# The end of a selective-scan layer: sharing the last products between two engines, and re-ordering the last sum

## The chip, the cores and the metric

The kernel runs on one core of one Trainium2 chip, as one launch. The metric is the device time of that launch in microseconds (us). TensorE (PE) multiplies matrices, VectorE (DVE) and GpSimd (POOL) do elementwise work, ScalarE (ACT) evaluates functions, and SyncE (SP) issues most DMAs. The engines run side by side and wait for each other through counting semaphores. Each engine works through its own instructions in program order.

## The reference

The input x is 2 sequences of 2048 rows of 128 values (float32 throughout). Cut to what matters:

```
def attn(x, ...):                                  # a Mamba layer
    xn = layer_norm(x, ln_g, ln_b)
    u, z = split(xn @ in_proj_w)                   # 256 channels each
    u = silu(depthwise_causal_conv(u, conv_w, conv_b))
    dt, Bm, Cm = split(u @ x_proj_w)               # 8, 16, 16 columns
    delta = softplus(dt @ dt_proj_w + dt_proj_b)
    # h[t] = exp(delta*A) * h[t-1] + delta*Bm*u    per channel, 16 states
    # y[t] = sum over the 16 states of h[t]*Cm[t], plus u*D
    return x + (y * silu(z)) @ out_proj_w

def ffn(x, ...):                                   # a layer of 8 experts
    expert = argmax(x @ centroids.T)
    y = expert_layer_of_that_expert(x)             # layer norm, 128 -> 512 -> 128
    alpha = sigmoid(x . centroids[expert])
    return alpha * y + (1 - alpha) * x

x = x + attn(layernorm(x), ...)
x = x + ffn(layernorm(x), ...)
```

## The kernel before

The program has two blocks, one after the other: `mamba_layer`, then `expert_layer`. No engine begins the second block before every engine has ended the first.

**The Mamba block.** The 4096 rows are worked in `CHUNKS` = 8 chunks of `C` = 512 time steps. Time lies along the free dimension. The 256 channels times 16 states of a chunk make `K` = 32 tiles of 128 partitions x 512 steps, numbered k. A tile holds 32 channels times 4 states. Four neighbouring tiles (`J` = 4) make a group `gr`, and there are 8 groups (`G`) in a chunk. Groups 0 to 3 belong to channel half 0 and groups 4 to 7 to half 1. For each tile k:

- ACT computes `da` = exp(delta*A).
- DVE multiplies `dbu` = w*B (`mul`), then runs the recurrence `h` = scan(da, dbu) (`scan`). It always does two `mul`, then two `scan`.
- POOL first copies the last column of the four tiles of a group into `carry`, the start of the next chunk. Then it multiplies each tile in place by C: `h` = h*C. Each product raises `hc_done`.
- PE adds up the states with `sum_states(f, pair)`. One call waits for the products of two groups (8 tiles) and does 8 matmuls with the 128x32 matrix `gather`. Each of them writes 32 of the 128 output partitions of `y_ps[half]`, which are `DG*q` to `DG*q+DG`. The order is j outside and the group i inside, so that two neighbouring matmuls write two different q:

```
for j in range(J):
    for i in range(2):
        q = 2 * (pair % 2) + i
```

`nsum_done` is raised after the eighth. Then DVE does `gate(f, half)`: `yg` = y_ps * silu(z). `project_out(f)` on PE multiplies `yg` by the output weights and adds the residual `base`, which ACT makes in `base_out`. It does one matmul with `base` and two with `yg` for each of the four 128-row blocks. `x1_out(f)` on ACT writes the result back to `x_all`, which the profile names `x_ext`.

Within the loop the sum of the last two groups and the second gate of a chunk are done in the next chunk, behind other work. In the last chunk (f = 7) there is no next one. After the loop PE does `sum_states(7, 3)` and `project_out(7)`, and DVE does 24 `bn_stats` (the statistics of the blocks 0 to 23 for the second layer, `SCORED` = 24), then `gate(7, 1)`, then 24 `bn_aggr`, which turn the statistics into means and variances. PE in chunk 7 also turns the expert weights over in groups 4 to 7 (`turn`, 128x128 transposes), and ACT copies each out (`turned_out`).

**The expert block.** It starts with the statistics of the last 8 row blocks on DVE, and with their transposes and scores on PE. A routing calculation on DVE follows, then the rows are written out, and 39 tiles are gathered, computed and scattered.

The order of the work is written out by hand. No scheduler is involved.

Of the kernel before, what the change touches and what calls it, by code (L numbers as in the profile page):

```python
# [5 lines left out]
P = 128  # L6
# [7 lines left out]
def mamba_layer(nc, x, in_proj_w, conv_w, conv_b, x_proj_w, dt_proj_w, dt_proj_b, A_log, D, out_proj_w,  # L14
# [19 lines left out]
    J = N // S  # L34
    K = G * J
    DA_RING, H_RING = 8, 16
    UZ = 3
    PAD = TAPS - 1
    EARLY = 2 * CB
    assert DM == P and N == S * J and K % H_RING == 0 and 2 * N + R <= P  # L40

    with ExitStack() as ctx:
# [6 lines left out]
        def sem(name):  # L49
            return ctx.enter_context(nc.semaphore(name))  # L50
# [114 lines left out]
        carry_saved = sem("carry_saved")  # L165
        hc_done = sem("hc_done")
        nsum_done = sem("nsum_done")
        diag_ready = sem("diag_ready")
        yg_done = sem("yg_done")
        op_done = sem("op_done")  # L170
# [42 lines left out]
        def walk(eng, body):  # L213


            body(0, first=True, second=True, finish=False)
            with eng.Fori(1, CHUNKS - 2) as f:
                body(f, first=True, second=True, finish=True)
            body(CHUNKS - 2, first=False, second=True, finish=True)
            body(CHUNKS - 1, first=False, second=False, finish=True)  # L220
# [65 lines left out]
        @block.gpsimd  # L286
        def _(pool):
            g = nc.gpsimd
            g.memset(w_xproj[:, :, :], 0.0)
            g.memset(w_dt[:, :], 0.0).then_inc(zeroed, 1)  # L290
            g.memset(neg_half[:, :], -0.5)
            g.memset(ident[:, :], 0.0)
            g.memset(spread[:, :, :], 0.0)
            g.memset(gather[:, :], 0.0)
            g.memset(carry[:, :, :], 0.0)
            for b in range(B):
                last = g.memset(xn_t[:, b * (PAD + L):b * (PAD + L) + PAD], 0.0)
            last.then_inc(iota_done, 1)
            pool.wait_ge(iota_done, 1)
            g.affine_select(out=ident[:, :], in_=ident[:, :], compare_op=ALU.not_equal, fill=1.0, base=0,  # L300
                            pattern=[[-1, P]], channel_multiplier=1)
            for q in range(Q):
                v = spread[:, q, :].rearrange("p (s d) -> p s d", s=S)
                g.affine_select(out=v, in_=v, compare_op=ALU.not_equal, fill=1.0, base=-DG * q,
                                pattern=[[0, S], [-1, DG]], channel_multiplier=1)
            for st in range(S):
                g.affine_select(out=gather[:, :], in_=gather[:, :], compare_op=ALU.not_equal, fill=1.0, base=-DG * st,
                                pattern=[[-1, DG]], channel_multiplier=1).then_inc(gather_step, 1)
                pool.wait_ge(gather_step, st + 1)
            g.memset(started[:, :], 0.0).then_inc(consts_ready, 1)  # L310

            def inverse_roots(part, lo, hi):
                pool.wait_ge(vareps_ready, part + 1)
                g.tensor_tensor(rstd[:, lo:hi], var_eps[:, lo:hi], neg_half[:, lo:hi], ALU.pow).then_inc(rstd_ready, 1)
                pool.wait_ge(var2_ready, part + 1)
                g.tensor_tensor(rstd2[:, lo:hi], var2[:, lo:hi], neg_half[:, lo:hi], ALU.pow).then_inc(rstd2_ready, 1)
            inverse_roots(0, 0, EARLY)
            pool.wait_ge(weights_in, 16 * WEIGHT_LOADS)

            for k in range(TAPS):  # L320
                last = g.tensor_tensor(w_tap[:, k, :], win[:, 0:DIN], conv_rep[:, :, k], ALU.mult)
            last.then_inc(wtap_ready, 1)
            inverse_roots(1, EARLY, BLOCKS)

            def softplus_sum(n):

                flat = delta[:, :, :]
                pool.wait_ge(g_ready, n + 1)
                g.tensor_tensor(flat, e[:, :, :], flat, ALU.subtract).then_inc(d1_done, 1)
                pool.wait_ge(d1_done, n + 1)  # L330
                g.tensor_tensor(flat, flat, relu[:, :, :], ALU.add).then_inc(delta_ready, 1)

            def body(f, first, second, finish):
                for gr in range(G):
                    if gr == 4 and second:
                        softplus_sum(f + 1)
                    pool.wait_ge(scan_done, K * f + J * gr + J)
                    at0 = (J * gr) % H_RING
                    g.tensor_copy(carry[:, at(slot(f) + 1, 1), J * gr:J * gr + J].rearrange("p o k -> p (o k)"),  # L339
                                  h[:, at0:at0 + J, C - 1]).then_inc(carry_saved, J)  # L340
                    pool.wait_ge(consts_ready, 1)
                    pool.wait_ge(carry_saved, K * f + J * gr + J)
                    if gr == 0:
                        pool.wait_ge(bcrep_landed, 64 * f + 64)
                    for j in range(J):
                        hk = h[:, at0 + j, :]
                        c_rep = bc_rep[:, at(f % 2, 1), J + j, :].rearrange("p o t -> p (o t)")
                        g.tensor_tensor(hk, hk, c_rep, ALU.mult).then_inc(hc_done, 1)  # L348
            walk(pool, body)

        @block.vector
        def _(dve):
# [54 lines left out]
            def gate(f, half):  # L407
                dve.wait_ge(nsum_done, 4 * f + 2 * half + 2)
                if half == 0 and (not isinstance(f, int) or f >= 1):
                    dve.wait_ge(op_done, f)  # L410
                dve.wait_ge(zg_done, 2 * f + half + 1)
                v.tensor_tensor(yg[:, half, :], y_ps[half][:, :],
                                zg[:, at(f % UZ, 1), half, :].rearrange("p o t -> p (o t)"),
                                ALU.mult).then_inc(yg_done, 1)
# [61 lines left out]
                    scan(f, k + 1)  # L476
            walk(dve, body)

            dve.wait_ge(x1_done, CHUNKS - 2)
            for i in range(SCORED):  # L480
                last = v.bn_stats(stats[:, i, :], x_all[:, i, :])
            last.then_inc(x1stats_done, 1)
            gate(CHUNKS - 1, 1)
            dve.wait_ge(x1stats_done, 1)
            for i in range(SCORED):
                v.bn_aggr(x1_mv[:, i, :], stats[:, i, :])
# [190 lines left out]
        def _(pe):  # L677
# [76 lines left out]
                                        start=False, stop=(j == J - 1))  # L754
                last.then_inc(nsum_done, 1)

            def project_out(f):
                pe.wait_ge(base_ready, f + 1)
                pe.wait_ge(yg_done, 2 * f + 2)
                for b in range(CB):  # L760
                    t.matmul(pa[1][:, P * b:P * b + P], ident[:, :], base[:, b, :], start=True, stop=False)
                    for half in range(HALVES):
                        last = t.matmul(pa[1][:, P * b:P * b + P], yg[:, half, P * b:P * b + P], w_out[:, half, :],
                                        start=False, stop=(half == HALVES - 1))
                last.then_inc(op_done, 1)

            pe.wait_ge(consts_ready, 1)
            transpose_x(0)
# [53 lines left out]
            def body(f, first, second, finish):  # L822
                for gr in range(G):
                    if gr + 1 < G:
                        spread_w(f, gr + 1)
                    elif second:
                        spread_w(f + 1, 0)
                    if second and gr == 0:
                        project_bc_dt(f + 1)
                        if first:  # L830
                            transpose_x(f + 2)
                        project_delta(f + 1, first)
                    if finish and gr == 1:
                        sum_states(f - 1, 3)
                    if first and gr in (1, 2):
                        project_u(f + 2, gr - 1)
                    if gr >= 3 and gr % 2:
                        sum_states(f, (gr - 3) // 2)
                    if first and gr == 3:
                        project_z(f + 2)  # L840
                    if finish and gr == 4:
                        if first:
                            pe.wait_ge(zg_done, 2 * f + 6)
                        elif second:
                            pe.wait_ge(dact_done, 2 * f + 3)
                        else:
                            pe.wait_ge(x1_done, f - 1)
                        project_out(f - 1)
                    if not first:
                        for m in scored_in(f, gr):  # L850
                            score_step(m)
                        for n in turned_in(f, gr):
                            turn(n)
            walk(pe, body)
            sum_states(CHUNKS - 1, 3)
            pe.wait_ge(x1_done, CHUNKS - 1)
            project_out(CHUNKS - 1)


def expert_layer(nc, x_ext, small_t, score, x1_mv, SCORED, W1, b1, W2, b2, w1_turned, w2_turned, x_rows, out):  # L860
# [577 lines left out]
```

## Time and profile before

| what | value |
| --- | --- |
| time, median of 3 runs | 705.13 us (704.73 to 705.14) |
| time of the profiled execution | 704.62 us |
| its span (first to last instruction) | 702.9 us |
| busy: PE, DVE, ACT, POOL | 69%, 85%, 54%, 69% |
| granted TensorE clock, mean | 0.853 of full speed |
| end of the Mamba block, start of the expert block | 554.45 us, 554.96 us |

Times of single instructions are counted from the start of the span. The profiled execution's time is 1.7 us more than its span. Busy shares are averages over two blocks that have little in common. What a change at the border of the two blocks is worth has to be read at that border. Every matmul and its weight load appear as two records where the operands are float32 and not transposed, so that a count "x16" in a row of PE stands for 8 matmuls of the code.

### The profile page before, as it was taken

How to read it: one execution, taken by the hardware profiler on the slowest of the kernel's cores; microseconds unless marked ns; L12 is line 12 of the kernel's file. 1: busy time of each engine (PE TensorE's matmuls, PEld its weight loads, DVE VectorE, ACT ScalarE, POOL GpSimd, SP SyncE). 2: the span in 40 equal slices, each digit the busy share in tenths (PEclk: the TensorE clock that was granted, in tenths of full speed). 3: DMA queues.
4: the chain of work that ended last, by engine and by line, in shares of the span. 5: the costliest groups of instructions: out<-in, count | busy, mean ns of one | idle time of the engine just before them, and what ended most of it. 6: DMA issues, size and time to landing. Idle time of an engine off the chain costs nothing. (4 is left out here: it accounts for less than half of the span.)

```text
span 702.9 us, 9101 instructions
## 1 busy us (share of the span) xinstructions
PE 483.1 (69%) x1999; PEld 237.5 (34%) x1999; DVE 599.1 (85%) x990; ACT 379.7 (54%) x653; POOL 486.9 (69%) x460
## 2 busy tenths in 40 slices
PE   0888659756883976688396764858884713888774
PEld 0333113222331322233122311422451402878773
DVE  3379999999999999999999999999999393656553
ACT  1577846664684666468466636753553101655552
POOL 5505877696777769677776977777677353577774
PEclk9998769996996999699699877887798755999998
DMA  7074533313603431360344147133402198887760
GB/s 176 18 155 99 97 89 81 75 34 86 123 0 86 80 77 33 86 123 0 82 82 78 30 104 209 21 83 101 177 1 120 42 306 245 302 303 263 276 232 19
DMA packets 45964, 80.69 MB, mean 115 GB/s; under 512 B 9005, under 2 KB 18545, under 8 KB 45680
## 3 DMA queue, kind: packets, MB, share of 16 engines
q1 hardware_dynamic: 41408, 74.67, 39.8%
q0 software_dynamic: 2496, 4.76, 2.7%
q10 hardware_dynamic: 2032, 0.95, 0.7%
q8 instruction: 9, 0.15, 0.1%
q14 instruction: 19, 0.16, 0.1%
HBM read 31.46 MB, written 9.45 MB: 58 GB/s over the span
## 5 line engine op out<-in xcount | busy, mean ns | idle before, releaser
L348 POOL TENSOR_TENSOR h<-h,bc_rep 128x512 f32<-128x512 f32 x256 | 330.7, 1325 | 10.7 <-POOL carry L339 2.8
L436 DVE TENSOR_TENSOR_SCAN h<-da,carry,dbu 128x512 f32<-128x512 f32 x256 | 312.7, 1263 | 0.6 <-PE y_ps L753 0.6
L594 ACT ACTIVATE da<-delta_rep,a_rep 128x512 f32<-128x512 f32 x256 | 175.2, 717 | 132.9 <-DVE h L436 132.2
L424 DVE TENSOR_TENSOR dbu<-w_ps,bc_rep 128x512 f32<-128x512 f32 x256 | 163.1, 683 | 0.0
L735 PE MATMUL w_ps<-w,spread 128*128 (+1 forms) x128 | 85.6, 756 | 103.6 <-DVE dbu L424 102.9
L753 PE MATMUL y_ps<-h,gather 128*32 128x512 f32 x512 | 125.9, 637 | 8.0 <-POOL h L348 8.0
L339 POOL COPY carry<-h 128x4 f32 (+1 forms) x64 | 12.0, 188 | 127.3 <-DVE h L436 127.3
L735 PEld LDWEIGHTS w_ps<-w,spread 128*128 128x128 f32 x128 | 23.6, 218 | 142.3 <-issue 88.3
L753 PEld LDWEIGHTS y_ps<-h,gather 128*32 128x32 f32 x512 | 28.6, 118 | 110.8 <-issue 95.7
L698 PE MATMUL pa<-xn_t,w_tap 128*128 (+1 forms) x128 | 59.5, 611 | 1.6 <-ACT xn_t L522 1.0
L1089 POOL DMA_INDIRECT rows<-x_rows,id_in x39 | 38.0, 975 | 22.0 <-DMA x_rows<-x_ext 10.4
L1100 POOL DMA_INDIRECT out<-done_rows,id_out x39 | 39.5, 1012 | 19.6 <-issue 15.8
L1227 DVE TENSOR_SCALAR xhat<-rows 128x128 f32<-128x128 f32 x39 | 13.7, 351 | 40.5 <-DMA rows<-x_rows,id_in 40.5
L1366 PE MATMUL f_bank<-xhat_t,now 128*128 128x128 f32 x312 | 44.4, 287 | 1.3 <-ACT xhat_t L1283 1.3
L1283 ACT ACTIVATE xhat_t<-f_bank,now 128x128 f32<-128x128 f32 x39 | 17.9, 458 | 49.1 <-PE f_bank L1355 48.4
L1377 PE MATMUL f_bank<-now,hidden_t 128*128 128x128 f32 x312 | 41.9, 278 | 0.0
L1366 PEld LDWEIGHTS f_bank<-xhat_t,now 128*128 128x128 f32 x312 | 39.5, 198 | 2.0 <-issue 1.9
L1377 PEld LDWEIGHTS f_bank<-now,hidden_t 128*128 128x128 f32 x312 | 38.3, 193 | 0.1
L698 PEld LDWEIGHTS pa<-xn_t,w_tap 128*128 128x128 f32 x128 | 24.2, 194 | 34.7 <-issue 33.4
L1299 ACT ACTIVATE hidden_t<-f_bank,now 128x128 f32<-128x128 f32 x78 | 24.4, 364 | 20.2 <-PE f_bank L1366 20.2
L1355 PE MATMUL f_bank<-f_ident,xhat 128*128 128x128 f32 x39 | 12.4, 319 | 25.4 <-DVE xhat L1227 25.2
L1236 DVE TENSOR_SCALAR hidden_t<-f_bank,now 128x128 f32<-128x128 f32 x78 | 23.6, 344 | 6.6 <-PE f_bank L1366 6.1
(184 smaller groups left out, 617.3 us busy)
## 6 DMA issues: line engine op xcount, KB each, us to landing
now<-record SPq DMA_DIRECT2D x39, 579.0 KB, 3.8
bc_rep<-bc_scratch SPq DMA_DIRECT2D x32, 512.0 KB, 10.2
delta_rep<-delta SPq DMA_DIRECT2D x256, 64.0 KB, 2.0
record<-w_turned SPq DMA_DIRECT2D x2, 2048.0 KB, 11.2
x_rows<-x_ext SPq DMA_DIRECT2D x4, 532.0 KB, 9.0
x_ext<-in_L_attn_x SPq DMA_DIRECT2D x4, 512.0 KB, 9.6
xn_t<-in_L_ffn_W SPq DMA_DIRECT2D x1, 2048.0 KB, 10.2
w_turned<-xn_t SPq DMA_DIRECT2D x1, 2048.0 KB, 13.8
```

The source lines that it names most:

```text
L348: g.tensor_tensor(hk, hk, c_rep, ALU.mult).then_inc(hc_done, 1)
L424: v.tensor_tensor(dbu[k % 2][:, :], w_ps[gr % 2][:, :], bc_rep[:, at(f % 2, 1), j, :].rearrange("p o t -> p (o t)"), ALU.mult).then_inc(mu ...
L436: v.tensor_tensor_scan(h[:, k % H_RING, :], da[:, k % DA_RING, :], dbu[k % 2][:, :], carry[:, at(slot(f), 1), k], ALU.mult, ALU.add).then_ ...
L594: a.activation(da[:, k % DA_RING, :], delta_rep[:, gr, :], ACT.Exp, scale=a_rep[:, gr, j:j + 1]).then_inc(exp_done, 1)
L698: last = t.matmul(pa[half][:, :], w_tap[:, k, P * half:P * half + P], xn_t[:, xn_cols(n, k)], start=(k == 0), stop=(k == TAPS - 1))
L735: t.matmul(w_ps[gr % 2][:, :], spread[:, q, :], w[:, at(f % 2, 1), half, :].rearrange("p o t -> p (o t)"), start=True, stop=True).then_inc ...
L753: last = t.matmul(y_ps[half][DG * q:DG * q + DG, :], gather[:, :], h[:, k % H_RING, :], start=False, stop=(j == J - 1))
L1089: g.indirect_dma_start(out=rows[:, u, :], out_offset=None, in_=x_rows, in_offset=IndexOn(id_in[:, i:i + 1], 0)).then_inc(rows_in[u], 16)
L1100: g.indirect_dma_start(out=out, out_offset=IndexOn(id_out[:, i:i + 1], 0), in_=done_rows[:, i % RING, :], in_offset=None, bounds_check=T - ...
L1299: last = a.activation(hidden_t[:, u % 2, P * c:P * c + P], bk[2 + u % 2][:, P * c:P * c + P], ACT.Relu, bias=now[:, u, B1_AT + c:B1_AT + c ...
L1366: last = t.matmul(bk[2 + 2 * half + u % 2][:, P * c:P * c + P], now[:, u, W1_AT + f0:W1_AT + f0 + P], xhat_t[:, u % 2, :], start=True, sto ...
L1377: last = t.matmul(bk[6 + u % 2][:, 0:D], hidden_t[:, u % 2, P * c:P * c + P], now[:, u, W2_AT + D * c:W2_AT + D * c + D], start=(c == 0), ...
```

## The change

It concerns what happens after the last scans of the last chunk. Nothing of the loop over the other chunks is touched.

- **POOL.** The last group of the last chunk (k = 28 to 31) has its own function, `last_group`. The copy into `carry` is gone for it, the products of k = 28 and 29 are each started as soon as their own scan is done, and those of k = 30 and 31 are no longer POOL's.
- **DVE.** After its last scan it multiplies k = 30 and 31 by C (`last_hc`). It then does 6 of the 24 `bn_stats`, the gate, the other 18 `bn_stats`, and the 24 `bn_aggr`.
- **PE.** `project_out` is split into `project_base` (4 matmuls with `base`) and `project_y` (8 matmuls with `yg`). For the last chunk the order is `project_base`, then `last_sum`, then `project_y`. `last_sum` does the 8 `gather` matmuls in the order of k, and for each of the last four waits for that tile's product alone. The four of group 6 come first and the four of group 7 after them.

```diff
+            def last_group(f):
+                for k in range(K - J, K - LAST_ON_DVE):
+                    pool.wait_ge(scan_done, K * f + k + 1)
+                    hk = h[:, k % H_RING, :]
+                    g.tensor_tensor(hk, hk, bc_rep[:, f % 2, J + k % J, :], ALU.mult).then_inc(hc_done, 1)
...
+                    if not second and gr == G - 1:
+                        last_group(f)
+                        continue
...
+            for k in range(K - LAST_ON_DVE, K):
+                dve.wait_ge(scan_done, K * (CHUNKS - 1) + k + 1)
+                hk = h[:, k % H_RING, :]
+                v.tensor_tensor(hk, hk, bc_rep[:, (CHUNKS - 1) % 2, J + k % J, :], ALU.mult).then_inc(last_hc, 1)
             dve.wait_ge(x1_done, CHUNKS - 2)
-            for i in range(SCORED):
+            for i in range(SCORED // 4):
+                v.bn_stats(stats[:, i, :], x_all[:, i, :])
+            gate(CHUNKS - 1, 1)
+            for i in range(SCORED // 4, SCORED):
                 last = v.bn_stats(stats[:, i, :], x_all[:, i, :])
             last.then_inc(x1stats_done, 1)
-            gate(CHUNKS - 1, 1)
...
+            def project_base(f):
                 pe.wait_ge(base_ready, f + 1)
+                for b in range(CB):
+                    t.matmul(pa[1][:, P * b:P * b + P], ident[:, :], base[:, b, :], start=(b == 0), stop=False)
+
+            def project_y(f):
                 pe.wait_ge(yg_done, 2 * f + 2)
                 for b in range(CB):
-                    t.matmul(pa[1][:, P * b:P * b + P], ident[:, :], base[:, b, :], start=True, stop=False)
                     for half in range(HALVES):
                         last = t.matmul(pa[1][:, P * b:P * b + P], yg[:, half, P * b:P * b + P], w_out[:, half, :],
-                                        start=False, stop=(half == HALVES - 1))
+                                        start=False, stop=(b == CB - 1 and half == HALVES - 1))
                 last.then_inc(op_done, 1)
...
+            def last_sum():
+                f = CHUNKS - 1
+                for k in range(K - 2 * J, K):
+                    if k == K - 2 * J:
+                        pe.wait_ge(hc_done, K * f + K - J)
+                    elif K - J <= k < K - LAST_ON_DVE:
+                        pe.wait_ge(hc_done, K * f + k + 1)
+                    elif k >= K - LAST_ON_DVE:
+                        pe.wait_ge(last_hc, k - K + LAST_ON_DVE + 1)
+                    q = k // J % Q
+                    last = t.matmul(y_ps[1][DG * q:DG * q + DG, :], gather[:, :], h[:, k % H_RING, :],
+                                    start=False, stop=(k % J == J - 1))
+                last.then_inc(nsum_done, 1)
+
             walk(pe, body)
-            sum_states(CHUNKS - 1, 3)
             pe.wait_ge(x1_done, CHUNKS - 1)
-            project_out(CHUNKS - 1)
+            project_base(CHUNKS - 1)
+            last_sum()
+            project_y(CHUNKS - 1)
```

On PE, the end of the Mamba block before: the last turned weight block (`pa<-ident,bc_rep`), the eight sum matmuls (`y_ps<-h,gather`), and then for each of four blocks one matmul with `base` and two with `yg`.

```order
L819 MATMUL pa<-ident,bc_rep 128x128 [waits wev_done]
L819 MATMUL pa<-ident,bc_rep 128x128 x3
L753 MATMUL y_ps<-h,gather 32x512 [waits hc_done]
L753 MATMUL y_ps<-h,gather 32x512 x7
L761 MATMUL pa<-base,ident 128x128 [waits yg_done,base_ready,x1_done]
L763 MATMUL pa<-w_out,yg 128x128 x2
```

The same place on PE in the changed kernel.

```order
L844 MATMUL pa<-ident,bc_rep 128x128 [waits wev_done]
L844 MATMUL pa<-ident,bc_rep 128x128 x3
L778 MATMUL pa<-base,ident 128x128 [waits base_ready,x1_done]
L778 MATMUL pa<-base,ident 128x128 x3
L890 MATMUL y_ps<-h,gather 32x512 [waits hc_done]
L890 MATMUL y_ps<-h,gather 32x512 x3
L890 MATMUL y_ps<-h,gather 32x512 [waits hc_done] x2
L890 MATMUL y_ps<-h,gather 32x512 [waits last_hc] x2
L784 MATMUL pa<-w_out,yg 128x128 [waits yg_done]
L784 MATMUL pa<-w_out,yg 128x128 x7
```

The four `base` matmuls stand ahead of the sum and no longer wait for `yg_done`, and the sum has five points of waiting instead of one.

On DVE, the end of the Mamba block before: the last two scans (`h<-da,carry,dbu`), the statistics, the gate (`yg<-y_ps,zg`) and the aggregates.

```order
L436 SCALAR_TENSOR_TENSOR h<-da,carry,dbu 128x512 [waits mul_done,exp_done] x2
L481 BN_STATS stats<-x_ext 128x6 [waits x1_done]
L481 BN_STATS stats<-x_ext 128x6 x23
L412 TENSOR_TENSOR yg<-y_ps,zg 128x512 [waits zg_done,nsum_done]
L486 BN_AGGR x_mv<-stats 128x2 [waits x1stats_done]
```

The same place on DVE in the changed kernel.

```order
L448 SCALAR_TENSOR_TENSOR h<-da,carry,dbu 128x512 [waits mul_done,exp_done] x2
L494 TENSOR_TENSOR h<-h,bc_rep 128x512 [waits scan_done] x2
L497 BN_STATS stats<-x_ext 128x6 [waits x1_done]
L497 BN_STATS stats<-x_ext 128x6 x5
L424 TENSOR_TENSOR yg<-y_ps,zg 128x512 [waits zg_done,nsum_done]
L500 BN_STATS stats<-x_ext 128x6 x18
L504 BN_AGGR x_mv<-stats 128x2 [waits x1stats_done]
L504 BN_AGGR x_mv<-stats 128x2 x23
```

Two products have come in ahead of the statistics, and 18 of the 24 `bn_stats` have moved from ahead of the gate to behind it.

## Rows read from the trace of the kernel before

**Rows 1.** The page: the costliest group of DVE (busy, mean ns | idle before, its releaser).

```profile
L436 DVE TENSOR_TENSOR_SCAN h<-da,carry,dbu 128x512 f32<-128x512 f32 x256 | 312.7, 1263 | 0.6 <-PE y_ps L753 0.6
```

**Rows 2.** Timeline around the border of the blocks: start, duration, engine, line, [idle before].

```profile
532.90 4.96 POOL L348 TENSOR_TENSOR h<-h,bc_rep 128x512 f32<-128x512 f32 x4
533.53 2.44 DVE L436 TENSOR_TENSOR_SCAN h<-da,carry,dbu 128x512 f32<-128x512 f32 x2
...
537.07 2.44 DVE L436 TENSOR_TENSOR_SCAN h<-da,carry,dbu 128x512 f32<-128x512 f32 x2
537.49 1.64 ACT L578 ACTIVATE base<-x_ext,shift_b,scale_b 128x128 f32<-128x128 f32 x4
...
539.42 4.71 DVE L481 BATCH_NORM_STATS2 stats<-x_ext 128x6 f32<-128x128 f32 x24
...
539.97 4.93 POOL L348 TENSOR_TENSOR h<-h,bc_rep 128x512 f32<-128x512 f32 x4
...
544.96 4.99 PE L753 MATMUL y_ps<-h,gather 128*32 128x512 f32 x16 [8.00 <-POOL h L348]
...
550.00 0.69 DVE L412 TENSOR_TENSOR yg<-y_ps,zg 128x512 f32<-128x512 f32 x1 [5.87 <-PE y_ps L753]
550.61 1.68 DVE L486 BATCH_NORM_AGGREGATE x_mv<-stats 128x2 f32<-128x6 f32 x24
...
552.25 0.39 PE L761 MATMUL pa<-base,ident 128*128 128x128 f32 x2
...
552.92 0.39 PE L761 MATMUL pa<-base,ident 128*128 128x128 f32 x2
...
553.85 0.60 ACT L585 ACTIVATE x_ext<-pa 128x512 f32<-128x512 f32 x1 [14.73 <-PE pa L763]
554.96 0.12 POOL L1056 MEMSET f_half<- 128x32 f32 x1 [10.05 <-POOLq L42]
```

**Rows 3.** Timeline, an earlier sum at full clock, and the full-width matmul ahead of it.

```profile
530.45 1.02 PE L746 MATMUL y_ps<-u,diag_d 128*128 128x512 f32 x2
...
531.40 3.63 PE L753 MATMUL y_ps<-h,gather 128*32 128x512 f32 x16
```

**Rows 4.** Windows inside that sum, line L753 alone: stretch, length, PE busy (records), clock.

```profile
531.45:531.80 0.35, 0.35 (x2) 1.00 0.00 0
531.90:532.05 0.15, 0.15 (x4) 1.00 0.00 0
```

**Rows 5.** DVE groups by shape, products with both operands in SBUF.

```profile
L404 DVE TENSOR_TENSOR w<-delta,u 128x1024 f32 x5 | 10.5, 2095 | 0.0
...
L451 DVE TENSOR_TENSOR delta<-e,delta 128x1024 f32<-128x1024 f32 x1 | 1.2, 1224 | 0.0
```

**Rows 6.** Windows of all engines (PE, PEld, DVE, ACT, POOL busy; PEclk): idle PE and its clock.

```profile
540.00:541.00 1.00, 0.00 (x0) 0.00 (x0) 1.00 (x7) 0.00 (x0) 1.00 (x1) 0.96 0.89 377
541.00:542.00 1.00, 0.00 (x0) 0.00 (x0) 1.00 (x7) 0.00 (x0) 1.00 (x2) 0.50 0.96 410
...
446.54:448.40 1.86, 0.00 (x1) 0.01 (x1) 1.86 (x3) 1.86 (x4) 0.21 (x1) 1.00 0.00 0
449.00:452.00 3.00, 3.00 (x10) 1.97 (x10) 3.00 (x4) 2.43 (x4) 3.00 (x3) 0.50 0.00 0
463.75:466.15 2.40, 0.64 (x4) 0.42 (x4) 2.40 (x4) 1.25 (x3) 2.25 (x3) 1.00 0.48 109
```

**Rows 7.** Timeline: first transposes of the expert block; a transpose pair at either clock.

```profile
556.97 1.09 PE L1329 MATMUL f_bank<-f_ident,x_ext 128*128 128x128 f32 x8 [3.21 <-POOL before L1069]
...
492.76 0.42 PE L805 MATMUL pa<-ident,x_ext 128*128 128x128 f32 x2
...
499.33 0.67 PE L805 MATMUL pa<-ident,x_ext 128*128 128x128 f32 x2
```

**Rows 8.** Windows around two of those, all engines, columns as in the windows above.

```profile
556.00:557.60 1.60, 0.63 (x6) 0.64 (x7) 1.53 (x16) 0.00 (x0) 0.76 (x5) 1.00 0.07 17
...
499.30:500.00 0.70, 0.69 (x3) 0.29 (x3) 0.70 (x2) 0.00 (x0) 0.70 (x2) 0.50 0.98 421
```

More of the change, by code:

```diff
@@ L37, in mamba_layer @@
     UZ = 3
+    LAST_ON_DVE = 2
     PAD = TAPS - 1
@@ L167, in mamba_layer @@
         nsum_done = sem("nsum_done")
+        last_hc = sem("last_hc")
         diag_ready = sem("diag_ready")
@@ L755, in sum_states, with project_out @@
                 last.then_inc(nsum_done, 1)
-            def project_out(f):
+            def project_base(f):
                 pe.wait_ge(base_ready, f + 1)
+                for b in range(CB):
+                    t.matmul(pa[1][:, P * b:P * b + P], ident[:, :], base[:, b, :], start=(b == 0), stop=False)
+            def project_y(f):
                 pe.wait_ge(yg_done, 2 * f + 2)
                 for b in range(CB):
-                    t.matmul(pa[1][:, P * b:P * b + P], ident[:, :], base[:, b, :], start=True, stop=False)
                     for half in range(HALVES):
                         last = t.matmul(pa[1][:, P * b:P * b + P], yg[:, half, P * b:P * b + P], w_out[:, half, :],
-                                        start=False, stop=(half == HALVES - 1))
+                                        start=False, stop=(b == CB - 1 and half == HALVES - 1))
                 last.then_inc(op_done, 1)
+            def project_out(f):
+                project_base(f)
+                project_y(f)
             pe.wait_ge(consts_ready, 1)
```

## The prediction

> **What bounds the kernel now.** I read the page first. DVE is the busiest engine, and its largest group, the 256 scans, has 0.6 us of idle time in front of it in all [rows 1]. The Mamba block is therefore DVE's own time up to its last scan, and the change leaves that stretch alone. What is left is the border of the two blocks, so I read the timeline there, and windows for TensorE's clock.
>
> The last two scans end at 537.07 + 2.44 = 539.51 [rows 2]. From there a chain runs with nothing beside it: POOL's four products of group 7 to 544.90, PE's sum from 544.96 to 549.95, the gate at 550.00, the projection to about 553.75, and ACT's copy of the result, which ends at 553.85 + 0.60 = 554.45. The expert block begins at 554.96 [rows 2]. The 24 `bn_stats` (539.42 to 544.13) lie under POOL's products, and the aggregates (550.61 to 552.29) lie under the projection. DVE's gate waits 5.87 us for the sum, and PE waits 8.00 us for POOL [rows 2]. Whatever moves the border at 554.45 moves the whole second block with it.
>
> **POOL and DVE: products.** POOL's group 6 is done at 532.90 + 4.96 = 537.86, and the scans of k = 28 and 29 are done at 533.53 + 2.44 = 535.97 [rows 2]. So POOL goes straight on. Its two products take 4.93/4 = 1.23 us each and end at about 540.4. DVE's two products have both operands in SBUF. The same operation over 1024 columns took 1.22 us with POOL quiet and 2.10 us on average beside POOL [rows 5]. Half of these is 0.61 and 1.05 us, so k = 31 is ready between 540.7 and 541.6. I take the middle. Nothing hangs on it as long as PE comes to it later.
>
> **PE: base first.** `base` is ready at 537.49 + 1.64 = 539.13 [rows 2]. One block's three matmuls take 552.92 - 552.25 = 0.67 us at full clock, 0.22 us each. Four of them run from 539.2 to 540.1. This work used to lie behind the gate.
>
> **PE: the sum.** A full-width matmul has two records and takes 1.02 us [rows 3]: two passes in turn. The record of a `gather` matmul lasts no less, but its 16 records took 3.63 us together [rows 3], and the windows show two in flight, then four while the steps change, 0.45 us apart [rows 4]. Eight steps of 0.43 us and a tail of 0.17 us make the 3.63. Before, neighbouring matmuls wrote different q, so I read these pairs as one pass of group 6 beside one pass of group 7. In the new order the four of group 6 come first, then the four of group 7. They have no different neighbour except at the change of group. If PE looks only one matmul ahead, group 7 starts when the last one of group 6 starts: 6 + 8 = 14 steps, 14 x 0.43 + 0.17 = 6.2 us. The bounds are 3.6 us (PE looks far enough ahead to run both groups at once, or the pairs are the two passes of one matmul) and 16 steps, 7.0 us (no overlap). I take 6.2 us, since the order now keeps the groups apart. The sum ends at 540.1 + 6.2 = 546.3. PE reaches k = 31 near 545, long after its product.
>
> The Trainium skill ("TensorE: Matmul & The Clock Gate", Part 3) says that small-M matmuls run at once when each lands in its own column group. It also says that matmuls start and end in program order. By that, group 7 could not start before the last pass of group 6 does, and the sum would take 15 steps, 6.6 us. That speaks against the new order. The trace agrees with concurrency [rows 4]. It does not show the order.
>
> **The gate and the tail.** The gate then starts at 546.35 instead of 550.00: 3.65 us earlier. Before, the gate was followed by 12 matmuls and ACT's copy, 4.45 us from the gate's start to 554.45 [rows 2]. Now PE has 8 matmuls there: 0.69 (gate) + 0.15 + 8 x 0.22 + 0.17 + 0.1 + 0.60 (ACT) = 3.5 us. But DVE has 18 `bn_stats` behind the gate at 4.71/24 = 0.196 us each (3.5 us) and the 24 aggregates (1.68 us). With 0.61 us from the gate's start to the next instruction [rows 2] and 0.1 us for its own semaphore, that is 5.9 us. DVE ends last now, 2.4 us behind ACT. The tail is 5.9 - 4.45 = 1.5 us longer than before. Between its product and the gate DVE idles instead: 6 `bn_stats` are 1.2 us, in a gap of 5 us.
>
> **The start of the expert block.** Its first PE work is 8 transposes, of which ACT needs four. They ran from 556.97 at full clock [rows 7, 8], 3.2 us after the last matmul. The clock falls when PE idles: here 4.0 us after PE went idle at 544.96 - 8.00 = 536.96, it went to 0.50 [rows 2, 6]. Now PE ends its projection near 549.1, the border is near 552.3, and the transposes follow 2.5 us after it as before: 5.7 us of idle time, so they will run at 1.2 GHz. Two transposes took 0.42 us at one place and 0.67 us at another, where the clock was 0.50 [rows 7, 8], so four cost about 0.5 us more. Later parts of the expert block start with a slow clock either way. When the clock comes back in its tile loop may move by a microsecond in either direction, and I take that at nothing.
>
> **Sum:** -3.65 + 1.5 + 0.5 = -1.65 us. The profiled execution took 704.62 us (span 702.9 and 1.7 around it) and would take 702.97. The median is 705.13, 0.5 above it, and on its scale this is 703.5.
>
> **The rivals.** About 0.2%, 1.4 us, is what a measurement of this kernel can tell from no change.
>
> *The sum keeps its overlap.* If the pairs of [rows 4] come about in a way that the new order leaves alone, the sum takes 3.6 us and the gate starts at 543.8: 6.2 us earlier. With tail and transposes that is -4.2 us, 700.9. For it: all 16 records came in pairs with no single one at the start, which fits a deep look-ahead too. Against: the groups are kept apart by eight records. With a clock that falls (next rival) it is about -2.6, 702.5.
>
> *The clock falls under the sum.* PE idles from 536.96 to 539.2, 2.2 us, then has only the short `base` matmuls. An idle stretch of 1.86 us was followed by 3 us at 0.50; a stretch of 1.75 us was not [rows 6]. If it falls near 541 as in this trace, the sum runs at 1.2 GHz for about 3.3 us, which costs half of that, 1.7 us: -1.65 + 1.7 = 0, 705.1.
>
> *Slower: the slow clock stays.* Then nearly all of the 14 steps take 0.85 us. With the first two at full clock the sum takes 0.9 + 12 x 0.85 + 0.2 = 11.3 us and ends at 551.4. The gate is 1.5 us late instead of early, and the tail and the transposes add 2.0: +3.5, 708.6. It decides from the point where the sum ends after 549.4 (549.95 - 2.0 + 1.4). Against: before, the clock came back 3 us into the sum. But then pairs ran, and now single 32-column passes would.
>
> **How the numbers follow.** The forecast (14 to 16 steps, full clock) gets 0.32, the kept overlap 0.22 with a fast clock and 0.15 with a falling one, the falling clock under a serial sum 0.25, the slow clock throughout 0.06. The predicted time is that of the likeliest case, 703.5 us; its own range, from 14 to 16 steps and half a microsecond for the tile loop, is 702.8 to 704.8. The range over the cases is 700.7 to 705.6: it leaves out the slow clock and the outer ends of the others. Faster by over 0.2% (below 703.7): 0.37 from the kept overlap and about 0.2 of the 0.32: 0.57. Slower: 0.06 and a little of the falling clock, 0.08. Same: 0.35.
>
> **What would show it.** Right: the eight `gather` matmuls take about 6.2 us with mostly single records in flight, start near 540.1, and DVE's aggregates are the last work of the block, 2.4 us after ACT's copy. The border lies near 552.3. The first four transposes after it take about 1.2 us. Wrong: 3.6 us for the sum with pairs in the windows; a clock of 0.50 between 541 and 546; ACT ending last; or DVE's products so slow that PE waits for k = 30.

## The result and the profile after

The changed kernel takes 700.72 us at the median (699.78 to 702.12, 6 runs). The kernel before takes 705.13 us (704.58 to 705.83, now 6 runs). The ratio is 0.9929, with a 95% interval of 0.9917 to 0.994. The forecast was 703.5 us. The direction was right, but the gain of 4.4 us is well over twice the 1.65 us of the sum. The range (700.7 to 705.6) just held the time, and that was luck: its lower end came from the rival in which the sum keeps its overlap and takes 3.6 us, and the sum took 6.9 us.

The profiled execution took 700.7 us, and its span is 698.9 us against 702.9 before. This is the border of the blocks in the changed kernel, from the timeline (start, duration, engine, line, operation).

```profile
536.03 1.63 ACT L596 ACTIVATE base<-x_ext,shift_b,scale_b 128x128 f32<-128x128 f32 x4
...
536.75 2.46 DVE L448 TENSOR_TENSOR_SCAN h<-da,carry,dbu 128x512 f32<-128x512 f32 x2
537.50 2.50 POOL L340 TENSOR_TENSOR h<-h,bc_rep 128x512 f32<-128x512 f32 x2
...
537.80 1.28 PE L778 MATMUL pa<-base,ident 128*128 128x128 f32 x8 [2.31 <-ACT base L596]
...
539.01 6.86 PE L890 MATMUL y_ps<-h,gather 128*32 128x512 f32 x16
539.11 2.04 DVE L494 TENSOR_TENSOR h<-h,bc_rep 128x512 f32<-128x512 f32 x2
...
545.91 0.69 DVE L424 TENSOR_TENSOR yg<-y_ps,zg 128x512 f32<-128x512 f32 x1 [3.60 <-PE y_ps L890]
546.52 3.57 DVE L500 BATCH_NORM_STATS2 stats<-x_ext 128x6 f32<-128x128 f32 x18
...
548.81 0.60 ACT L603 ACTIVATE x_ext<-pa 128x512 f32<-128x512 f32 x1 [11.15 <-PE pa L784]
550.12 1.69 DVE L504 BATCH_NORM_AGGREGATE x_mv<-stats 128x2 f32<-128x6 f32 x24
552.09 0.12 POOL L1097 MEMSET f_half<- 128x32 f32 x1 [12.09 <-POOLq L43]
...
554.10 1.97 PE L1370 MATMUL f_bank<-f_ident,x_ext 128*128 128x128 f32 x8 [5.39 <-POOL before L1110]
```

Beside [rows 2], the reader is to see four things. The last scan ends at 539.21 instead of 539.51. The gate starts at 545.91 instead of 550.00. DVE's aggregates end last, at 551.81, while ACT is done at 549.41. And the expert block begins at 552.09, 2.87 us earlier. From the last scan to the border it is 12.9 us instead of 15.4. So the border gives 2.9 of the 3.9 us by which the span is shorter.

The sum is none of those that I had thought of. These are windows inside it, for line L890 alone (stretch, length, PE busy and number of records, granted clock; then share and rate of the DMA engines).

```profile
539.10:539.80 0.70, 0.70 (x1) 0.50 0.88 374
540.80:541.50 0.70, 0.70 (x2) 0.50 1.15 492
542.30:542.60 0.30, 0.30 (x3) 1.00 0.00 0
543.20:543.50 0.30, 0.30 (x4) 1.00 0.00 0
545.00:545.25 0.25, 0.25 (x2) 1.00 0.00 0
```

At 539.1 one record is in flight. At 543.2 there are four, a pair and its successor overlapping. At 545.0 there are two, one record and its successor. The weight loads of the timeline (PEld) come one to a step where passes run alone (two at the very start), and two or three where pairs start:

```profile
539.01 0.18 PEld L890 LDWEIGHTS y_ps<-h,gather 128*32 128x32 f32 x2 [0.22 <-POOL h L340]
...
541.58 0.18 PEld L890 LDWEIGHTS y_ps<-h,gather 128*32 128x32 f32 x1 [0.68 <-issue]
542.25 0.14 PEld L890 LDWEIGHTS y_ps<-h,gather 128*32 128x32 f32 x3 [0.50 <-issue]
542.68 0.14 PEld L890 LDWEIGHTS y_ps<-h,gather 128*32 128x32 f32 x2 [0.29 <-issue]
...
544.86 0.11 PEld L890 LDWEIGHTS y_ps<-h,gather 128*32 128x32 f32 x1 [0.32 <-issue]
```

The starts of the 16 matmul records, read one by one, agree: four passes alone, four pairs, four alone. That is 12 steps. The clock was at half speed until about 542. Without that, the sum would have taken 12 x 0.43 + 0.17 = 5.3 us.

The rest of the gain is 48 us further on. GpSimd gathers seven tiles of rows, waits for the first finished tile, and scatters it. Before, the first tile was done by DVE at 599.97 + 0.35 = 600.32 and the scatter started at 603.49. Timeline of the kernel before:

```profile
599.97 0.35 DVE L1248 SCALAR_TENSOR_TENSOR done_rows<-y,rows,base 128x128 f32<-128x128 f32 x1
...
603.49 1.03 POOL L1100 DMA_INDIRECT out<-done_rows,id_out  x1 [7.28 <-issue]
604.82 0.98 POOL L1089 DMA_INDIRECT rows<-x_rows,id_in  x1 [0.30 <-issue]
606.10 1.02 POOL L1100 DMA_INDIRECT out<-done_rows,id_out  x1 [0.30 <-DVE done_rows L1248]
```

The same place in the changed kernel:

```profile
597.18 0.35 DVE L1289 SCALAR_TENSOR_TENSOR done_rows<-y,rows,base 128x128 f32<-128x128 f32 x1
...
598.44 1.08 POOL L1141 DMA_INDIRECT out<-done_rows,id_out  x1 [5.29 <-DVE done_rows L1289]
```

The wait between the first tile and its scatter is 3.17 us before and 0.91 us after. From there GpSimd does scatter and gather in turn, 2.6 us a pair, with 0.3 us between them. The end of the span follows the first scatter by 99.4 us (before), by 100.5 us (after), and by 99.5 to 101.8 us in the other runs, whether the wait was long or short. So what is lost at the first scatter is not made up later.

The timeline names this idle time "issue", which means that nothing in the profile released it. The view of the transfers shows two packets of the instruction queue within it, while the packets of the weights take most of the DMA engines' time. Here is the kernel before, from 600.4 to 603.4.

```profile
q1 hardware_dynamic: 196, 0.80, 65.3%
q14 instruction: 2, 0.02, 1.9%
```

Those two packets start 1.1 and 1.5 us after the tile is done. In the changed kernel the first packet of that queue after the tile starts at 599.07, when the scatter is already running.

### The profile page after: what moved, and what is told of

It reads as the page before. It is cut to its first block and busy times, and to the rows that moved or that the text cites. A ratio compares the mean times of both kernels' runs of the same rounds, so it can differ in the third digit from the quotient of the medians.

```text
span 698.9 us, 9098 instructions
## 1 busy us (share of the span) xinstructions
PE 485.5 (69%) x1999; PEld 237.0 (34%) x1999; DVE 601.4 (86%) x992; ACT 379.6 (54%) x653; POOL 484.5 (69%) x457
## 5 line engine op out<-in xcount | busy, mean ns | idle before, releaser
L360 POOL TENSOR_TENSOR h<-h,bc_rep 128x512 f32<-128x512 f32 x252 | 325.7, 1324 | 10.6 <-POOL carry L351 2.8
L753 PE MATMUL w_ps<-w,spread 128*128 (+1 forms) x128 | 82.3, 729 | 105.6 <-DVE dbu L436 104.7
L753 PEld LDWEIGHTS w_ps<-w,spread 128*128 128x128 f32 x128 | 23.1, 214 | 143.8 <-issue 89.8
```

The costliest lines, as they stand in the source:

```text
L753: t.matmul(w_ps[gr % 2][:, :], spread[:, q, :], w[:, at(f % 2, 1), half, :].rearrange("p o t -> p (o t)"), start=True, stop=True).then_inc ...
```

## The experiments

Each kernel ran in five rounds beside the kernel before on the same chip. The kernel before took 705.5, 707.06 and 706.63 us at the median in the three groups, so that ratios compare better than times. The third column is the time from the end of the last scan to the first instruction of the expert block, the fourth from the first finished tile to the first scatter, both from the profiled execution. The changed kernel did not run again in these groups, so a comparison with it goes by two ratios.

| kernel | ratio (95%) | scan to border, us | tile to scatter, us |
| --- | --- | --- | --- |
| before | 1 | 15.4 | 3.2 |
| changed | 0.9929 (0.9917 to 0.994) | 12.9 | 0.9 |
| e1 order only | 1.0036 (1.0022 to 1.0049) | 18.0 | 3.9 |
| e2 share only | 0.9905 (0.989 to 0.9919) | 13.1 | 0.9 |
| e3 interleaved | 0.9906 (0.989 to 0.9922) | 11.1 | 0.9 |
| e4 stats ahead | 0.9898 (0.9882 to 0.9913) | 10.7 | 0.9 |
| e5 GpSimd code moved back | 0.9966 (0.9951 to 0.998) | 12.9 | 3.2 |
| e6 GpSimd code moved ahead | 0.9964 (0.995 to 0.9977) | 16.0 | 0.9 |
| e7 clock kept | 0.9924 (0.9907 to 0.994) | 12.9 | 0.9 |
| e8 routing later | 0.9953 (0.9936 to 0.9971) | 12.9 | 0.9 |
| e9 interleaved, 16 ahead | 0.9874 (0.9857 to 0.9891) | 9.2 | 0.9 |
| e10 base only | 0.9993 (0.9981 to 1.0004) | 14.5 | 3.1 |
| e11 blocks of two | 0.9917 (0.9902 to 0.9932) | 11.2 | 0.9 |

**e1, the order of the sum alone**, in the kernel before (`tail` is true for group 7 of the last chunk):

```diff
-                for j in range(J):
-                    for i in range(2):
+                for i, j in [(i, j) for i in range(2) for j in range(J)] if tail else [(i, j) for j in range(J) for i in range(2)]:
```

> The kernel before with one thing changed: the last eight sum matmuls come as four of group 6, then four of group 7, still behind one wait for all products. Theory 'order': the distance in the queue, not the single waits of the changed kernel, keeps the groups apart, so the sum needs 12 steps in place of 8, the pairs being the last two matmuls of group 6 beside the first two of group 7. The sum starts at half clock as before (3 us of it), so it grows from 4.99 us to about 6.7 us and the time by 1.7 us, to about 706.8. Rival 'waits': the order costs nothing when no wait stands between, the sum stays at 5.0 us with all records in pairs, and the time at 705.1. Rival 'no overlap across groups' would give 16 steps, about 8.4 us and 708.5.

The time rose by 0.36%, 2.5 us. Windows inside its sum, line L753:

```profile
545.90:546.60 0.70, 0.70 (x1) 0.50 0.00 0
546.80:547.40 0.60, 0.60 (x2) 0.50 0.00 0
549.90:550.30 0.40, 0.40 (x4) 0.50 0.00 0
```

This is the same pattern as in the changed kernel (one record, later four), with no wait between the matmuls. The waits of the changed kernel are not what keeps the groups apart. The sum took 7.6 us instead of 5.0 and not 6.7, because the clock stayed low for more of it. The order on its own is a loss.

**e2, the shared products alone**, in the kernel before:

```diff
+                        for k in range(K - J, K - 2):
+                            pool.wait_ge(scan_done, K * f + k + 1)
...
+            for k in range(K - 2, K):
+                dve.wait_ge(scan_done, K * (CHUNKS - 1) + k + 1)
...
+                if tail:
+                    pe.wait_ge(last_hc, 2)
```

> The kernel before with only the products shared: POOL does k = 28 and 29, DVE k = 30 and 31, no other change (24 statistics ahead of the gate, interleaved sum behind both waits, base matmuls in the projection). Theory: the sum starts at 541.2, when DVE's second product is done, in place of 544.96, runs partly at half clock and ends near 545.7; DVE's statistics end at 541.1 + 4.7 = 545.8, so the gate starts at 545.9, 4.1 us earlier, the tail keeps its 4.45 us, and the border and the time move by 4 us, to about 701. Rival: DVE's statistics or the contention of DVE and POOL hold the gate, and the gain is under 3 us.

The ratio 0.9905 is below that of the whole change, by 0.24 points, with intervals that overlap at their ends (0.9917 to 0.994 and 0.989 to 0.9919). The timeline agrees with the theory only in part. The sum took 6.01 us at a half clock for most of it, and the border came 2.4 us sooner after the last scan, not 4. Another 2.3 us are at the first scatter, which was not in the expectation. Together they are 4.6 us, and the ratio stands for 6.7. About 1 us of the rest is between the border and the first tile in this trace (44.3 us against 45.4); why is not shown.

**e3, the sum interleaved**, in the changed kernel:

```diff
-                for k in range(K - 2 * J, K):
+                for k in [K - 2 * J + J * i + j for j in range(J) for i in range(2)]:
```

> The changed kernel with the sum in the order 24, 28, 25, 29, 26, 30, 27, 31, each with its own wait. Theory 'order': 8 steps of paired records. At half clock for the first 3 us as in the changed kernel the sum takes about 5.2 us in place of 6.9, at full clock 3.6 or a little more for the waits of k = 29 to 31. The gate starts 1.6 us or more earlier and the whole block ends as much earlier, since DVE's 18 statistics hang on the gate: about 699.0 against 700.7 for the changed kernel. Rival 'products late': the waits for k = 30 and 31 take up the gain, and the time stays at 700.7.

The sum took 4.8 us instead of 6.9, the border came 1.75 us earlier after the last scan, and the ratio fell from 0.9929 to 0.9906. The time 698.85 is close to the 699.0 expected. The two intervals overlap a little, so that the border in the trace is the firmer evidence. Waiting for k = 29 to 31 took up nothing.

**e4, all statistics ahead of the gate**, in the changed kernel:

```diff
-            for i in range(SCORED // 4):
-                v.bn_stats(stats[:, i, :], x_all[:, i, :])
-            gate(CHUNKS - 1, 1)
-            for i in range(SCORED // 4, SCORED):
+            for i in range(SCORED):
                 last = v.bn_stats(stats[:, i, :], x_all[:, i, :])
             last.then_inc(x1stats_done, 1)
+            gate(CHUNKS - 1, 1)
```

> The changed kernel with all 24 statistics ahead of the gate, as in the kernel before. Theory 'DVE ends last': DVE has 541.1 + 4.7 = 545.8 for them, just before the sum ends at 545.9, so the gate is not delayed. Behind it DVE has only the aggregates (2.3 us from the gate's start), ACT ends last at 549.4, the border moves from 552.1 to 549.9, and the time by 2.2 us, to about 698.5. Rival: the expert block takes back what the border gives, since something else (transfers, the tile loop) sets when its tiles start, and the time moves by less than 1 us.

The border came 2.2 us earlier after the last scan, and the time was 698.27 us. DVE's tail behind the gate had been the end of the block, and the border's gain reached the end of the kernel.

**e5, GpSimd's code moved back**, in the changed kernel. Nine waits that are already met become five instructions:

```diff
                         last_group(f)
+                        for _ in range(9):
+                            pool.wait_ge(consts_ready, 1)
```

> The changed kernel with five more instructions in GpSimd's program, all waits that are already met, behind its last product. They cost nothing where they stand (GpSimd is done 11 us before the border) but move the code of the expert block's first scatter by five instructions, to the place that it has in the kernel before. Theory 'code position': in the kernel before, GpSimd has its first done tile at 45.4 us after the border but starts the first scatter only 3.1 us later, with code loads in between; in the changed kernel it starts 0.9 us later. Every scatter and gather follows at a fixed pace, so the end moves with it. Moving the code back brings the stall back, and the time grows by 2.2 to 3 us, to about 703.2. Rival 'timing': the stall comes from when the block runs, or from its clock, and the time stays at 700.7.

The ratio went from 0.9929 to 0.9966, 2.6 us. In its timeline the first tile is done at 599.05 + 0.35 = 599.40 and the first scatter starts at 602.63:

```profile
599.05 0.35 DVE L1291 SCALAR_TENSOR_TENSOR done_rows<-y,rows,base 128x128 f32<-128x128 f32 x1
...
602.63 1.03 POOL L1143 DMA_INDIRECT out<-done_rows,id_out  x1 [7.38 <-DVE done_rows L1291]
```

**e6, GpSimd's code moved ahead**, in the kernel before:

```diff
-                    pool.wait_ge(consts_ready, 1)
+                    if second or gr >= 6:
+                        pool.wait_ge(consts_ready, 1)
```

> The kernel before with five fewer instructions in GpSimd's program: in six groups of the last chunk the wait for the constants, long met, is left out. The code of the first scatter stands where it stands in the changed kernel, and nothing else is changed. Theory 'code position': the 3.1 us between the first done tile and the first scatter shrink to 0.9 us, and the time falls by 2.2 us, to about 702.9. Together with the tail of the Mamba block (2.6 us shorter in the changed kernel) this makes up the whole measured change. Rival 'timing': no change, 705.1.

The ratio is 0.9964, 2.5 us less than the kernel before, with no work removed. In its timeline:

```profile
600.57 0.35 DVE L1249 SCALAR_TENSOR_TENSOR done_rows<-y,rows,base 128x128 f32<-128x128 f32 x1
601.82 1.09 POOL L1101 DMA_INDIRECT out<-done_rows,id_out  x1 [4.85 <-DVE done_rows L1249]
```

The two together settle it: the stall goes with the place of the scatter's code in GpSimd's program. All 13 traces agree. With 593 GpSimd instructions ahead of the border (before, e1, e5, e10) the wait is 3.1 to 3.9 us, with 588 it is 0.9 us. In e5 the timeline puts the idle time down to DVE's tile, though that was done 3.2 us earlier.

**e7, TensorE's clock kept up at the border**, in the changed kernel:

```diff
             project_y(CHUNKS - 1)
+            for i in range(3):
+                t.matmul(y_ps[0][:, :], ident[:, :], u[:, 0, 0, :], start=True, stop=True)
```

> The changed kernel with three full-width matmuls without use (into a bank that nobody reads) behind the projection, so that PE idles about 3 us instead of 5.4 us before the expert block's transposes. They end before the border, at about 551.3. Theory 'clock on the path': the transposes and perhaps the score matmuls run at full clock, the scores are there 0.5 to 1.1 us earlier after the border, and the time falls by as much, to about 700.0. Rival 'hidden': the weight records' transfers set when the rows land, and the time stays at 700.7.

The mechanism worked. In its timeline the transposes are as fast as in [rows 7], and the scores follow 0.9 us earlier after the border than in the changed kernel:

```profile
554.47 1.09 PE L1372 MATMUL f_bank<-f_ident,x_ext 128*128 128x128 f32 x8 [2.82 <-POOL before L1112]
```

The time did not follow beyond noise: 0.9924 against 0.9929. In this trace the first tile is done 47.8 us after the border, against 46.9 us in e5 and 45.8 us in e6 on the same chip, so the 0.9 us can't be seen there either.

**e8, a later routing**, in the changed kernel:

```diff
-            then(v.tensor_reduce(best[:, :], score[:, :, :], AX.X, ALU.max))
+            for _ in range(4):
+                then(v.tensor_reduce(best[:, :], score[:, :, :], AX.X, ALU.max))
```

> The changed kernel with the first reduction of the routing calculation done four times instead of once, 0.45 us each, 1.35 us more on VectorE ahead of everything that the rows' write waits for. Theory 'clock on the path': this chain is on the path, and the time grows by 1.35 us, to 702.1. Rival 'hidden': the rows' write is queued behind the weight records' transfers and lands when these are through, and the time grows by less than half of that.

0.9953 against 0.9929 is 1.7 us, the 1.35 us of the longer chain within the intervals. That speaks for the chain being on the path, but the lower end of the interval, 0.9936, would allow the rival's half. For e7, a gain of 0.9 us would be a ratio of 0.9916, well within its interval, so e7 rules out neither theory. Whether the rows' write then waits behind the weight packets stays open too.

**e9, the two gains together**, in the changed kernel: the loop of e3, and

```diff
-            for i in range(SCORED // 4):
+            for i in range(2 * SCORED // 3):
```

> The changed kernel with the interleaved sum (24, 28, 25, 29, ...) and 16 of the 24 statistics ahead of the gate instead of 6, both edits having gained alone. The gate starts about 5 us after the last scan, DVE's 16 statistics just fit ahead of it, and the 8 behind it and the aggregates end 4.0 us after the gate's start, about 0.5 us behind ACT's copy. From the last scan to the border: 9.3 us, against 12.9 in the changed kernel and 10.7 and 11.1 with either edit alone. Theory: the time falls by as much, to 0.988 of the kernel before or a little under. Rival: the expert block takes the rest back, and the ratio is that of the single edits, 0.990.

0.9874: both gains add up, and this is the fastest version, 9 us below the kernel before on its chip. From the last scan to the border it is 9.2 us.

**e10, the base matmuls alone**, in the kernel before: the four matmuls with `base` stand ahead of the last `sum_states`, the eight with `yg` behind the gate.

> The kernel before with only the four base matmuls moved ahead of the sum. They run near 539.2, while POOL is still at its products, and break PE's 8 us of idle time. The sum starts as before, behind POOL; the projection behind the gate has 8 matmuls instead of 12 and is 0.9 us shorter. From the last scan to the border 14.5 us instead of 15.4, and the time 0.9 us lower, ratio 0.9987. The stall at the first scatter is as before, since GpSimd's code is. Rival: the short work ahead changes nothing in the clock and the border moves less than 0.5 us; or it keeps the clock up and the sum takes 3.6 instead of 5.0 us, for 2.2 us in all, ratio 0.9968.

The border came 0.95 us earlier after the last scan, as expected from the rows. The sum took its 5.0 us again, partly at half clock. The ratio 0.9993 has an interval that includes 1, so the time can't confirm it.

**e11, blocks of two**, in the changed kernel:

```diff
-                for k in range(K - 2 * J, K):
+                for k in [K - 2 * J + J * i + j + m for j in (0, 2) for i in range(2) for m in range(2)]:
```

> The changed kernel with the sum in the order 24, 25, 28, 29, 26, 27, 30, 31: two matmuls of a group, then two of the other. In the changed kernel and in the one with the order alone, group 7 started when four passes (two matmuls) of group 6 were left. Theory 'look-ahead of two matmuls': with only two in a row all passes find a partner, the sum takes 8 steps, begins with pairs, and the time is that of the interleaved kernel, 0.25% below the changed kernel, ratio 0.9905. Rival 'look-ahead of one': the first passes of each block run alone, 10 steps or more, ratio near 0.992.

Windows inside its sum, line L890:

```profile
539.90:540.60 0.70, 0.70 (x2) 0.50 0.88 374
542.50:542.80 0.30, 0.30 (x4) 1.00 0.03 0
544.20:544.50 0.30, 0.30 (x4) 1.00 0.00 0
```

Two records are in flight from the start, and pairs to the end. From the last scan to the border it is 11.2 us, as in e3. Its ratio, 0.9917, lies between the two expectations, and its interval holds both, so the trace and not the time decides for a look-ahead of two matmuls. A longer one is excluded by the changed kernel and e1, where the first four passes ran alone.

## Why the prediction was wrong

**The step that failed is "Whatever moves the border at 554.45 moves the whole second block with it"**, and with it the "Sum", which has no term behind the border but the 0.5 us of the transposes. The change has five instructions fewer on GpSimd ahead of the expert block (a copy and two products, and two waits). That moved the first scatter out of a stall of 2.3 us. e5 and e6 show both directions at 2.5 to 2.6 us of time. No reading of the rows of the border would have given this. The row that could have pointed to it was the one of the first scatter, idle 7.28 us with "issue" as the reason.

**PE: the sum.** The pairs were rightly read as passes of two different groups. The step "PE looks only one matmul ahead, 14 steps" was mis-sized: it looks two ahead (changed kernel, e1, e11), and the sum has 12 steps (changed kernel, e1). At full clock this would be 5.3 us. I had 6.2.

**The clock falls under the sum** was put down as a rival and came true in the profiled execution: 0.50 until about 542, about 1.5 us of cost. It was also one of the signs of being wrong that the prediction named. So the sum took 6.9 us and ended at 545.86, 0.4 us ahead of the forecast, which itself comes from the earlier start.

**PE: base first.** It started at 537.80, not at 539.2, as ACT had `base` ready 1.5 us earlier: the last transposes of the weights began at 534.84 instead of 536.30. Why they did is not shown. e10 gives its value alone, 0.95 us at the border, against 4 x 0.22 = 0.9 forecast.

**POOL and DVE: products.** DVE's two took 2.04 us, near the upper bound of 2.1, but not in two equal halves. The view of line L494 gives the shorter and the longer one (ns, shortest, median, longest):

```profile
L494 DVE TENSOR_TENSOR h<-h,bc_rep x2: 677/1056/1435, 539.1 to 540.5; 128x512 f32<-128x512 f32 x2
```

The first, beside GpSimd's last product, took 1.44 us and the second, with GpSimd quiet, 0.68 us. GpSimd's took 1.25 us each. Neither was waited for.

**The gate and the tail** was right. From the gate's start to DVE's end it took 545.91 to 551.81, 5.9 us, with ACT 2.4 us ahead of it, and e4 confirms that DVE was the bound. From the gate to the start of the expert block the tail grew by 1.2 us, not 1.5. The difference is a small gain that was missed: the border follows DVE's end by 0.3 us, where it had followed ACT's by 0.5 us.

**The start of the expert block.** The clock was low, as forecast, and the score's copy on DVE starts 7.43 us after the border instead of 6.97. The 0.5 us is in the trace, but the first tile was done 45.4 us after the border in both kernels. In e7 taking it away brought nothing that could be measured.

**The sum with what was measured:** the last scan itself -0.30, scan to border -2.57, border to first tile +0.08, first tile to scatter -2.26, and +1.13 from the first scatter to the end of the span make the -3.92 us between the profiled executions (704.62 and 700.70). The 0.30 and the 1.13 us are differences of one execution each; the same stretches differ by as much between the other kernels.

The parts of the change are not of equal worth. The sharing alone gives at least as much as the whole (e2, where the first scatter is out of the stall too). At the border, the order by tile takes 1.7 us back (e3), the statistics behind the gate take 2.2 us (e4), and the base matmuls give 0.9 us (e10, where the time can't confirm it).

## What to carry to other kernels

When PE has small matmuls that write different column groups (here the 32 output partitions of one q), keep neighbours in different groups: here only what stood within two matmuls of each other ran together, whatever waits another order saved. Work that fits into a gap ahead of a late instruction belongs there and not behind it: count which engine ends the block before moving it. And when a change adds or removes instructions, look further down in the same engine's program for idle time with no releaser, or with one that was done microseconds before. Move such code by a few idle instructions in a control kernel before crediting an edit with the gain.

## What the runs showed of the hardware

- TensorE ran a pass of one column group beside a pass of another that stood up to four passes further on, ahead of passes that stood between. In the changed kernel and in e1 group 7 started in the fifth step, with the fifth of the eight passes of group 6; with two matmuls in a row (e11) no pass was alone. Whether the limit is two matmuls or four passes is not separated. The Trainium skill says in "TensorE: Matmul & The Clock Gate", Part 3, that matmuls start and end in program order. The pairs here do not agree with that, and the measurement decides. If each group's passes run in their own order, the matmul of k = 28 started at 542.25, in the fifth of the 12 steps, and that of k = 27, which stands ahead of it, in the seventh. So the order of the program, said above to hold for every engine, does not hold for the starts of these passes.
- The first scatter on GpSimd started 0.9 us after its tile, or 3.1 to 3.9 us with five more instructions ahead of it in GpSimd's program. In the kernel before, two packets of the instruction queue run in that time, beside weight packets that take 65.3% of the time of the 16 DMA engines in the window shown. That the code's load is what GpSimd waits for is inferred; the dependence on the position is shown.
- A DVE product with both operands in SBUF took 1.44 us where GpSimd was at work for its first 0.9 us, and 0.68 us with GpSimd quiet.
